# One-hot ids of an embedding look-up laid in three padded runs, compared into one run

**Profiler page.** How to read it: one execution, slowest core, us unless ns; L and a number is a source line. 1 busy time by engine, 2 the same in 40 slices (tenths; PEclk the granted TensorE clock), 3 DMA queues, 4 the chain that set the end, 5 groups by cost and what they waited for, 6 DMA issues and landing times.

```text
span 426.7 us, 14073 instructions
## 1 busy us (share of the span) xinstructions
PE 355.8 (83%) x6222; PEld 327.4 (77%) x6222; DVE 231.8 (54%) x696; ACT 141.3 (33%) x295; POOL 285.6 (67%) x264
## 2 busy tenths in 40 slices
PE   0857878787998789898998899898989799787936
PEld 0857878787997789787987789778979799776725
DVE  2968846584546553585437544586348454542120
ACT  3243615151261425151251325151342335151331
POOL 4888777787777877787777886768776775710000
PEclk9989989998999999999999999999998999899988
DMA  7999723332311521232212521243112421200000
GB/s 211 243 231 234 202 78 98 78 81 70 81 52 47 155 77 52 52 124 79 75 49 55 152 73 49 52 128 86 53 52 54 129 53 38 52 22 3 2 3 0
DMA packets 18497, 36.54 MB, mean 86 GB/s; under 512 B 5676, under 2 KB 7477, under 8 KB 18436
## 3 DMA queue, kind: packets, MB, share of 16 engines
q1 hardware_dynamic: 9844, 18.59, 16.2%
q0 software_dynamic: 8192, 16.79, 15.7%
q10 hardware_dynamic: 400, 0.26, 0.2%
HBM read 35.61 MB, written 0.01 MB: 83 GB/s over the span
## 4 chain that ended last, share of the span: by engine, by line
PE 73%; ACT 8%; issue 8%; DMA 7%; DVE 3%; SPq 1%; ACTq 0%
PE look L270 20%; PE look L272 18%; PE prod L284 12%; PE mlp L296 9%; PE mlp L302 6%; ACT emb L435 5%; DMA byj<-in_tbl 5%; PE look L256 3%; DMA emb<-in_tbl 2%; ACT emb L445 1%; PE mlp L291 1%; PE look L296 1%; DVE hot L541 1%; DVE table_lo L530 1%; DVE feats L416 1%
## 5 line engine op out<-in xcount | busy, mean ns | idle before, releaser
L234 POOL DMA_INDIRECT rows<-in_tbl,index x256 | 284.7, 1112 | 89.4 <-issue 75.6
L270 PE MATMUL look<-hot,table_hi 125*128 125x256 f32 x720 | 190.7, 302 | 30.8 <-DVE hot L541 20.4
L541 DVE TENSOR_SCALAR hot<-id_rows,row_ids 125x512 fp32r<-125x512 int32 (+1 forms) x400 | 168.9, 472 | 79.1 <-PE look L272 78.0
L272 PE MATMUL look<-hot,table_lo 125*128 125x256 f32 x720 | 183.9, 291 | 0.0
L270 PEld LDWEIGHTS look<-hot,table_hi 125*128 125x128 f32 x720 | 144.2, 200 | 36.8 <-issue 17.4
L272 PEld LDWEIGHTS look<-hot,table_lo 125*128 125x128 f32 x720 | 144.4, 201 | 1.4 <-issue 1.1
L445 ACT COPY emb<-look 128x128 f32<-128x128 f32 x176 | 50.0, 445 | 199.3 <-PE look L272 146.5
L284 PE MATMUL prod<-emb 128*26 128x26 f32 x4096 | 52.9, 193 | 31.9 <-issue 23.7
L284 PEld LDWEIGHTS prod<-emb 128*26 128x26 f32 x4096 | 44.1, 104 | 41.4 <-issue 33.2
L435 ACT COPY emb<-look 128x512 f32<-128x512 f32 x64 | 64.1, 1166 | 0.0
L563 DVE STREAM_TRANSPOSE byj<-prod 128x832 f32<-128x832 f32 x16 | 16.8, 1050 | 73.9 <-PE prod L284 73.9
(11 more groups left out here) (43 smaller groups left out, 65.8 us busy)
## 6 DMA issues: line engine op xcount, KB each, us to landing
id_rows<-in_ids_t SPq DMA_DIRECT2D x40, 256.0 KB, 3.7
rows<-in_tbl,index POOLq DMA_INDIRECT x256
emb<-in_tbl SPq DMA_DIRECT2D x8, 448.0 KB
id_rows<-in_ids_t SPq DMA_DIRECT2D x8, 128.0 KB
byj<-in_tbl SPq DMA_DIRECT2D x2, 448.0 KB
byj<-in_tbl SPq DMA_DIRECT2D x1, 560.0 KB
w_sb<-in_w SPq DMA_DIRECT2D x2, 256.0 KB
w_sb<-in_w SPq DMA_DIRECT2D x1, 512.0 KB
```

Of the source, the lines that this page charges most:

```text
L234: nc.gpsimd.indirect_dma_start(out=rows[r][:, i * DIM:(i + 1) * DIM], out_offset=None, in_=tables[f], in_offset=bass.IndirectOffsetOnAxis( ...
L270: nc.tensor.matmul(banks[i][:, 0:MACRO], table_hi[k + i][0:ROWS_P, c, :], seen, start=(c == 0), stop=False)
L272: last = nc.tensor.matmul(banks[i][:, 0:MACRO], table_lo[k + i][0:ROWS_P, c, :], seen, start=False, stop=(c == CHUNKS[k] - 1))
L541: nc.vector.tensor_scalar(hot[x % OHR][0:ROWS_P, 0:n, :], id_rows[0:ROWS_P, k:k + n, :], row_ids[CHUNKS[k]][0:ROWS_P, c:c + 1], None, ALU. ...
```

**Starting point.**

| | before |
|---|---|
| time, median of 3 runs | 427.56 us (427.49 to 429.86) |
| profiled execution | 428.51 us, span 426.7 us |
| TensorE matmul busy | 355.8 us (83%) |
| VectorE busy | 231.8 us (54%) |
| ScalarE busy | 141.3 us (33%) |
| GpSimd busy | 285.6 us (67%) |
| chain that ended last | TensorE 73%, ScalarE 8%, DMA 7%, VectorE 3% |
| TensorE's wait for one-hot tiles (look L270 <- DVE hot L541) | 20.4 us, 6 times, longest 12.4 us |
| VectorE idle between 11.8 and 44.5 us, ended by the rounded tables | 2.13 + 1.21 + 1.04 + 1.46 us |

**Computes.**

```python
e = jnp.stack([tbl_0[ids[:, 0]], ..., tbl_26[ids[:, 26]]], axis=1)      # 2048 x 27 x 128
dot = jnp.einsum('bnd,bmd->bnm', e, e)
z = dot.reshape(2048, 27 * 27)[:, [i * 27 + j for j in range(1, 27) for i in range(j)]]
h = jnp.concatenate([z, dense_ctx], axis=1)                             # 351 + 16
h = jnp.maximum(h @ W_top1 + b_top1, 0.0)                               # 512
h = jnp.maximum(h @ W_top2 + b_top2, 0.0)                               # 256
y = h @ W_top3
```

**Change tried.** The ids of each group are stored in DRAM with 2 zero ids of padding for each table (516 ids for a group of two tables, 258 for the group of one). They are loaded in three runs of 172 (or 86) ids, each run followed by a gap of 2 elements in SBUF. The comparison reads the three runs and writes its result into one run of 516 (or 258) elements without gaps. TensorE reads the same 256 columns for each table as before. The number and the order of the instructions of every engine stay the same.

```diff
+ID_RUNS = 3
+HOT_W = MACRO + 2
...
-        id_rows = sb("id_rows", [P, NO, MACRO], i32)
-        hot = [sb(f"hot{s}", [P, 2, MACRO], f32r) for s in range(OHR)]
+        id_rows = [sb(f"id_rows{g}", [P, ID_RUNS, n * HOT_W // ID_RUNS + 2], i32) for g, (k, n) in enumerate(GROUPS)]
+        hot = [sb(f"hot{s}", [P, 2 * HOT_W], f32r) for s in range(OHR)]
...
-                sp.dma_start(id_rows[:, k:k + n, :],
-                             ids_t[m:m + 1, k:k + n, :].broadcast_to([P, n, MACRO])).then_inc(ids_in[g], 16)
+                width = n * HOT_W // ID_RUNS
+                ids = ids_t[m:m + 1, k * HOT_W:(k + n) * HOT_W].rearrange("o (a b) -> o a b", a=ID_RUNS)
+                sp.dma_start(id_rows[g][:, :, 0:width], ids.broadcast_to([P, ID_RUNS, width])).then_inc(ids_in[g], 16)
...
-                        seen = hot[x % OHR][0:ROWS_P, i, :]
+                        seen = hot[x % OHR][0:ROWS_P, i * MACRO:(i + 1) * MACRO]
...
-                    nc.vector.tensor_scalar(hot[x % OHR][0:ROWS_P, 0:n, :], id_rows[0:ROWS_P, k:k + n, :],
+                    width = n * HOT_W // ID_RUNS
+                    nc.vector.tensor_scalar(hot[x % OHR][0:ROWS_P, 0:n * HOT_W].rearrange("p (a b) -> p a b", a=ID_RUNS),
+                                            id_rows[g][0:ROWS_P, :, 0:width],
                                             row_ids[CHUNKS[k]][0:ROWS_P, c:c + 1], None, ALU.is_equal
                                             ).then_inc(hot_made, 1)
...
     ids_t = ids[:, one_hot].reshape(-1, MACRO, len(one_hot)).transpose(0, 2, 1)
+    pads = np.zeros((len(ids_t), 2 * (HOT_W - MACRO)), ids.dtype)
+    ids_t = np.concatenate([x for k in range(0, N_ONE_HOT, 2) for x in
+                            (ids_t[:, k:k + 2].reshape(len(ids_t), -1), pads[:, :len(ids_t[0, k:k + 2]) * (HOT_W - MACRO)])],
+                           axis=1)
```

**Effect.** The kernel now needs 7.0% more time.

The changed kernel takes 456.58 us (median of 4 runs, 454.4 to 459.13) against 428.71 us for the kernel before: ratio 1.070, 95% interval 1.065 to 1.075. The forecast was 446.5 us, 439 to 451. The profiled execution took 455.61 us with a span of 453.8 us.

What follows compares the result with a forecast made beforehand. TensorE was taken to bound the kernel, with VectorE's comparisons mostly ahead of it. To 427.6 us came 13 us for the macro ends and 6 us for the prelude: about 446.5 us, between 439 and 451 us.

Steps and rivals of the forecast that it cites:

- The slow rate: VectorE's comparisons: three source runs against one result run bring the slow rate, 0.27 us (512) or 0.14 us (256) more each.
- The prelude: 40 comparisons of 512 in a row: 10.8 us more, less 5.8 us of VectorE waiting, plus 1.4 us: about 6 us.
- The end of the macro: VectorE never rests from the turned blocks on, TensorE right behind: 2 x 0.27 + 10 x 0.14 = 1.9 us, seven times: 13.3 us.
- the ring of six tiles: Groups 0 to 4: it and VectorE's idle time before the products hide the slower comparisons; 8 TensorE steps take about 3.8 us.

**Why the forecast had the direction and not the size.**

**The slow rate: right, and the main cause.** The forecast was that a source in three runs against a result in one run costs VectorE its fast rate. Eight comparisons of 516 took 5.34 us (0.67 us each) where eight of 512 had taken 3.25 us (0.41 us each). This is the main cause of the outcome: with every partition's ids loaded in one piece, the kernel took 450.1 us with three runs and 428.0 us with two, 22.1 us of the 27.6 us that the changed kernel lost (456.1 against 428.5 us beside it). With two runs instead of three, still with a gap, padding and one run of result, the comparisons' busy time was 145.3 us as before (145.2), and the kernel was within 1.8% of before; with the ids also loaded in one piece its ratio was 1.000 (0.996 to 1.005). With the three runs kept and only the loading in pieces taken away, the kernel still took 450.1 us, 4.9% (4.2 to 5.6) over the kernel before. So the slow comparisons are the larger part of the loss of 6.5 to 7.0%. Where three stretches of the source touched, without gaps, eight comparisons of 258 took 2.33 us instead of 3.19: it is the gaps between three runs that count. Not tried was four runs, so an odd number and more than two are not told apart. The Trainium skill ("VectorE: DVE Perf Modes", "What auto-detection actually checks") asks for outermost counts of source and result that are both even or equal. The traces agree with it only if the three touching stretches that the code names for the result count as one run of 516: taken as three against three they would be equal, and 0.67 us says that the fast rate was lost. What makes them one, the tool chain or the engine, no run shows.

**The prelude: right, with some luck in the size.** Forecast was 6 us, from 40 comparisons of 0.27 us more, less VectorE's idle time. The prelude ended at 54.24 us in place of 48.14, 6.1 us later. With three runs in the prelude alone the kernel took 436.6 us against 430.5 us of the kernel before beside it, 6.2 us more. The idle time was read from one execution, though. In five profiles with fast comparisons in the prelude it ended between 43.0 and 48.5 us, in part by when the tables came, and in four with slow ones between 53.4 and 54.3 us.

**The end of the macro: right in mechanism, too large.** VectorE never rests between the turned blocks and the last tile of group 5, and TensorE follows it, as forecast. But 1.9 us a macro were forecast; TensorE's stage of group 5 went from 2.82 to 4.30 us, 1.5 us. The forecast took the eight last comparisons of 256 as 2.19 us, as in a quick macro; in four of the seven they took 2.32 to 2.54 us already, and in the changed kernel 3.13 to 3.19. With three runs in groups 4 and 5 of the seven macros alone the kernel took 438.1 us against 430.5, 7.6 us more (5.5 us, 2.5 to 8.4, by the ratio of 1.013), where 13.3 had been forecast for them.

**The step that failed: everything else was taken to be hidden or free.** The forecast said that in groups 0 to 4 the ring of six tiles and VectorE's idle time hide the slower comparisons, and it had no term for the loads. With three runs in groups 0 to 3 of the seven macros alone the kernel was slower by 1.4% (0.7 to 2.0), some 6 us. The ring did keep TensorE from waiting: after the prelude it waited for one-hot tiles for 0.5 us in all, against 0.3 us before, and its stages of groups 0, 2 and 3 took 3.9 to 4.1 us in every kernel. In its profile the extra time lies in the first products (5.7 us a macro in place of 5.05) and in groups 1 and 4 (0.5 us each), of which more below; how much of it comes from the loads and how much from the later comparisons is open. What was missed is that the ids of a group now arrive in three pieces for each partition. The number of packets of that queue rose from 9,844 to 22,132 for nearly the same bytes (18.6 and 18.7 MB). With the gaps stored in DRAM, so that each partition's ids come in one piece again, the kernel took 450.1 us against 456.1 us of the changed one beside it: the pieces cost 6.0 us. Without them the kernel lies inside the forecast's range, so the missing term for the loads is enough to account for the miss of the range. That line of the diff was in the text and was priced at nothing, without a reason given. The loads are not spread evenly over a macro. The 3 us ahead of the first products of one macro and their first 2 us (columns: stretch, us, TensorE busy, granted clock, DMA share, GB/s), before, after, and with the three runs kept and the ids in one piece:

```profile
238.00:241.00 3.00, 3.00 (x28) 1.00 0.76 209
241.00:243.00 2.00, 1.81 (x152) 1.00 0.34 104
```

```profile
251.00:254.00 3.00, 3.00 (x27) 1.00 1.04 295
254.00:256.00 2.00, 1.54 (x115) 1.00 0.67 156
```

```profile
249.20:252.20 3.00, 3.00 (x27) 1.00 0.69 222
252.20:254.20 2.00, 1.91 (x145) 1.00 0.64 164
```

Next to these arrivals TensorE's first products took 5.9 us in place of 5.05, with waits for which the profile has no releaser; with one piece they took 5.4. The DMA share at the start of the products was much the same with pieces and without (0.67 and 0.64), while TensorE was busy for 1.54 and 1.91 us, so the share does not give the cost. Whether the pieces delay TensorE's instructions, or something else in the products, was not tried.

**What is left.** By the medians the changed kernel with one piece is 21.6 us over the kernel before. Prelude and group 5 account for 6.1 + 7 x 1.5 = 16.6 us of them, so some 5 us were in no term of the forecast. The stages show where most of them lie: features and group 1, right behind the first products, took 5.9 us a macro with one piece against 5.0 before. TensorE did not wait for tiles in group 1; it ran at the lower level of its clock for part of it. Two macros of the kernel before, then two with three runs and one piece, group 1 alone (TensorE busy, granted clock, DMA share, GB/s):

```profile
199.34:203.27 3.93, 3.93 (x36) 1.00 0.27 76
247.12:251.05 3.93, 3.93 (x36) 1.00 0.26 68
```

```profile
207.93:212.65 4.72, 4.72 (x34) 0.80 0.37 81
360.15:365.49 5.34, 5.34 (x35) 0.69 0.24 61
```

Features and group 1 held such a stretch in one of six macros before, in four and in five in the two profiles of the changed kernel, and in five with one piece. With two runs of source, so with fast comparisons, it was four in one profile and three in another, so it does not go with the slow comparisons alone. Two neighbouring macros of the changed kernel, all engines (after the busy times: granted clock, DMA share, GB/s):

```profile
197.80:247.50 49.70, 44.10 (x775) 39.79 (x774) 36.73 (x84) 15.92 (x35) 30.27 (x32) 1.00 0.30 74
247.50:299.00 51.50, 45.38 (x774) 41.08 (x773) 36.87 (x84) 15.84 (x34) 30.28 (x32) 0.97 0.28 72
```

The one at full clock (2.4 GHz) took 49.7 us, 1.9 more than before; the one with a stretch at the lower level took 51.5 us. Before, the tail ran at 0.93 and took 49.1 us; after, with the same work, at 0.80 and 52.5 us (in a second profile of the changed kernel at 0.87 and 52.3 us, with one piece at 0.90 and 50.3 us):

```profile
377.60:426.70 49.10, 32.49 (x686) 28.05 (x684) 9.46 (x56) 13.69 (x29) 0.00 (x0) 0.93 0.01 2
```

```profile
401.30:453.80 52.50, 36.31 (x686) 31.29 (x684) 9.47 (x56) 13.72 (x29) 0.00 (x0) 0.80 0.01 2
```

Why the clock falls there, how much of it the slow comparisons bring on, and how much is the chance of one execution, no run separates. The kernel before itself ranged from 424 to 438 us: beside these runs, from 425.4 us at a mean clock of 0.972 to 438.4 us at 0.934. Nor do the parts add up. Three runs in the prelude alone, in groups 0 to 3 alone and in groups 4 and 5 alone cost 1.5, 1.4 and 1.3%, 4.1% added up, while the changed kernel lost 6.5 to 7.0%. The other 10 us or so (7 us by the medians) are in none of the parts and stay open.

**The range** (439 to 451 us) was made around the path alone. It would have held the changed kernel with one piece, 450.1 us, but in part by luck: there the end of the macro was forecast some 3 us too large, and the time at the lower clock was not forecast at all. It left no room for a cost off that path.

**What to carry to other kernels.**

When an operand's layout changes, look first at whether the engine keeps its rate: here three runs with gaps in the source, where two were free, made a comparison 1.6 times as long, while the instruction count and order stayed. Then price the slower instruction only where its engine has no idle time before the consumer (the prelude and the last group here), with the durations of several occurrences and not of the quickest. And do not leave the load that fills the new layout without a term: here the same ids in three pieces for each partition cost 6.0 us, which the share of the DMA engines did not show.

**What the runs showed of the hardware.**

GpSimd became quicker, though nothing of it was changed. Its gathers before and after, over the whole span:

```profile
L234 POOL DMA_INDIRECT rows<-in_tbl,index x256 | 284.7, 1112 | 89.4 <-issue 75.6 <-PE look L256 9.9 <-DMA index<-in_index_t 3.9
```

```profile
L239 POOL DMA_INDIRECT rows<-in_tbl,index x256 | 248.7, 971 | 148.3 <-issue 73.5 <-PE look L261 70.7 <-DMA index<-in_index_t 4.1
```

One gather alone takes about 0.95 us. Before, those that fell on a row of fast comparisons took up to 4.3 us; here one is held while VectorE makes six of them from 234.00 to 236.44 us (before, timelines of GpSimd and of VectorE):

```profile
232.69 0.94 POOL L234 DMA_INDIRECT rows<-in_tbl,index  x1 [0.30 <-issue]
233.94 3.33 POOL L234 DMA_INDIRECT rows<-in_tbl,index  x1 [0.30 <-issue]
```

```profile
234.00 2.44 DVE L541 TENSOR_SCALAR hot<-id_rows,row_ids 125x512 fp32r<-125x512 int32 x6
```

At the slow rate this does not happen in the macros, and the gathers' busy time fell by 36 us. It was worth nothing here, since GpSimd then waited 70.7 us for TensorE in place of 9.9. The Trainium skill ("SBUF — State Buffer", "Who interferes with whom") says that a VectorE operation in a two-port mode and GpSimd exclude each other from a shared pair of ports; the trace agrees, with 0.95 against 3.33 us.

The second unexpected thing is the cost of the pieces: 12,288 more packets in a queue that carried nearly the same bytes made the kernel 6.0 us longer, although the load of a group of ids still landed in 4.2 to 4.5 us in the median (3.7 before, 3.6 with one piece). At the fast rate, two pieces came with a loss of 1.1% (0.4 to 1.8) and one piece with none, but the profiles of these two kernels differ in the prelude and not in the length of the macros.
